# Query tiles beside the attention, DMA-turned keys and queries, two keys to a word for half the scores, routing by groups of tiles

## What was changed

- Queries: only tile 0 is made in set-up; tile t is made in the slots of the attention (normalised on DVE, turned and projected on TensorE, rounded on GpSimd) 11 units and more ahead of its first use. `qT` is a ring of three tiles, without the zero padding: a head's scores use 64 rows, the upper or the lower half. The square root of the first layer norm is a power on GpSimd.
- Keys and queries are turned by DMA transposes instead of TensorE and copies.
- Words: the first 1024 keys of a unit keep one byte to a word (8 blocks); the other 1024 are stored as bytes, two keys to a word (4 blocks). The DMA turns 12 blocks, and GpSimd unpacks the packed four into 8 blocks of bf16. Only the first half needs the 1024 taken off: 4 matmuls for 8. Values are laid out by even and odd keys to match. The words' ring turned is 6 deep for 4, and the head matmuls follow the scores by 8 steps for 6.
- Values are rounded and turned in the first slots of the attention, and `wp` scaled there.
- Routing runs once for tiles 0 to 5, 6 to 11, 12 to 14 and 15, with wide operations and larger gaps between the steps; roots are one power each on GpSimd, where Newton steps stood. The running count of the tokens of an expert is a sum of matmuls over the masks.
- Loads: tile 0 of x and the contexts' quarters come on their own; 20 experts' weights load during the attention, into the room of the set-up.

```diff
-        NB, NW, MR = 4, 3, 8
-        words = sb("words", [P, NW, T], U16)
-        pT = sb("pT", [P, NB, NT, P], F16)
...
+        QR = 3
...
+        q4 = sb("q4", [P, H, 4, HD], BF16)
+        qT = sb("qT", [P, QR, PAIRS, P], BF16)
...
+        NB, NW, NU, MR = 6, 3, 3, 8
+        WIDE, PACKED = NT // 2, NT // 4
+        CHUNKS = WIDE + PACKED
+        words = sb("words", [P, NW, CHUNKS * P], U16)
+        pT = sb("pT", [P, NB, CHUNKS, P], F16)
+        pU = sb("pU", [P, NU, PACKED, 2, P], BF16)
...
+        wide_bytes = words[:, :, 0:WIDE * P].bitcast(U8).rearrange("p b (t two) -> p b t two", two=2)
+        packed_bytes = words[:, :, WIDE * P:CHUNKS * P].bitcast(U8)
+        turned_bytes = pT[:, :, WIDE:CHUNKS, :].bitcast(U8).rearrange("p b c (q two) -> p b c two q", two=2)
+        turned = pT[:].bitcast(U16)
...
+        GROUPS = [range(0, 6), range(6, 12), range(12, LAST), range(LAST, NT)]
...
-        LAG_X, LAG_V = 3, 6
+        LAG_X, LAG_U, LAG_V = 3, 6, 8
...
+        def query_at(i):
+            if i == 0:
+                return 1
+            t = (i + 21) // H
+            return t if (i + 21) % H == 0 and 1 < t < NT else None
+        def query_issue(i):
+            t = (i + 9) // H
+            return t if (i + 9) % H == 0 and 0 < t < NT else None
+        SCATTERS = [[121 + 6 * n for n in range(6 * K)], [121 + 6 * n for n in range(6 * K)],
+                    [121 + 2 * n for n in range(3 * K)], [121 + 2 * n for n in range(K)]]
...
+        def keys_of(kt):
+            if kt < NT // 2:
+                return slice(kt * P, (kt + 1) * P)
+            c, two = divmod(kt - NT // 2, 2)
+            start = T // 2 + 2 * c * P + two
+            return slice(start, start + 2 * P - 1, 2)
...
+        def tensor_query(t):
...
+                ins = nc.tensor.transpose(half_b[:, c * P:(c + 1) * P], xh[:, c * P:(c + 1) * P], ident[:])
...
+                nc.tensor.matmul(half_b, xqT[:, c, :], wq[:, c, :], start=(c == 0), stop=False)
...
+            nc.tensor.matmul(half_b, ones[:], rows[:, 0:D], start=False, stop=True).then_inc(q_mm, 1)
...
         def tensor_setup():
+            query = tensor_query(0)
+            run_until(query, 11)
+            tensor_project_k(0)
+            run_all(query)
+            for n in range(1, NI):
+                tensor_project_k(n)
             tensor_project_v()
...
+            half = slice((h % 2) * P // 2, (h % 2 + 1) * P // 2)
-            return nc.tensor.matmul(out, qT[:, t, h, :], kT[:, h // 2, k0:k0 + 512], start=True, stop=True)
+            return nc.tensor.matmul(out, qT[half, t % QR, h // 2, :], kT[half, h // 2, k0:k0 + 512], start=True, stop=True)
...
+        def tensor_heads_wide(u):
             t, h = divmod(u, H)
             cols = slice(h * HD, (h + 1) * HD)
...
+            for kt in range(WIDE):
+                nc.tensor.matmul(bank(7)[:, cols], pT[:, u % NB, kt, :], v_int[:, kt, cols], start=(kt == 0), stop=False)
                 if kt % 2 == 0:
                     nc.tensor.matmul(bank(7)[:, cols], minus_offset[:], v_corr[:, kt // 2, cols], start=False, stop=False)
...
+        def tensor_heads_packed(u):
+            h = u % H
+            cols = slice(h * HD, (h + 1) * HD)
+            pe.wait_ge(p_unpacked, u + 1)
+            for c in range(PACKED):
+                for two in range(2):
+                    ins = nc.tensor.matmul(bank(7)[:, cols], pU[:, u % NU, c, two, :], v_int[:, WIDE + 2 * c + two, cols],
+                                           start=False, stop=(c == PACKED - 1 and two == 1))
+            ins.then_inc(heads_mm, 1)
...
+            for t in range(tiles[0]):
+                nc.tensor.matmul(ranks, ones_sq[:], mask[:, t:t + 1, :].broadcast_to([P, n, E]), start=(t == 0), stop=False)
+            pe.wait_ge(mask_out, g + 1)
+            ins = nc.tensor.matmul(ranks, before[:], mask[:, tiles[0]:tiles[-1] + 1, :].rearrange("p n e -> p (n e)"),
+                                   start=(tiles[0] == 0), stop=(n == 1))
+            for i, t in enumerate(tiles[:-1]):
+                ins = nc.tensor.matmul(ranks[:, (i + 1) * E:], ones_sq[:], mask[:, t:t + 1, :].broadcast_to([P, n - 1 - i, E]),
+                                       start=False, stop=(i == n - 2))
+            ins.then_inc(rank_mm, 1)
...
+        def vector_query(t):
...
+            nc.vector.tensor_scalar(xh[:], x_sb[:, t, :], mean_all[:, t, 0:1], rstd_all[:, t:t + 1],
+                                    ALU.subtract, ALU.mult).then_inc(x_normed, 1)
...
+            vstep(nc.vector.tensor_reduce(q_max[:], q_sb[:], AX.X, ALU.max, apply_absolute_value=True))
...
+            nc.vector.tensor_scalar(q_rec[:], q_rec[:], 0.25, None, ALU.mult).then_inc(q_scale, 1)
...
-            nc.scalar.activation(bytes_of[:, u % NW, half * (T // 2):(half + 1) * (T // 2), 0:1],
+            out = wide_bytes[:, u % NW, :, 0:1] if half == 0 else packed_bytes[:, u % NW, :].unsqueeze(2)
+            nc.scalar.activation(out,
                                  banks[:, b0:b0 + 2, :].rearrange("p m (n o) -> p (m n) o", o=1), ACT.Exp,
...
+        def gpsimd_query(t):
...
+            pstep(nc.gpsimd.tensor_tensor(q_sb[:], q_sb[:], q_rec[:].unsqueeze(2).broadcast_to([P, H, HD]), ALU.mult))
...
+            pstep(nc.gpsimd.tensor_scalar(q_sb[:], q_sb[:], 127.0, -127.0, ALU.min, ALU.max))
...
+            nc.gpsimd.tensor_scalar(q4[:, :, 0, :], q_sb[:], ROUND, ROUND, ALU.add, ALU.subtract).then_inc(q_hi, 1)
...
+            nc.gpsimd.tensor_copy(q4[:, :, 1, :], q4[:, :, 0, :]).then_inc(q_cut, 1)
...
+            nc.gpsimd.tensor_copy(q4[:, :, 2, :], q4[:, :, 0, :]).then_inc(q_cut, 1)
...
+        def gpsimd_unpack(u):
+            pool.wait_ge(p_turned[u % NB], 16 * (u // NB + 1))
+            pool.wait_ge(heads_mm, u - NU + 1)
+            nc.gpsimd.tensor_copy(pU[:, u % NU], turned_bytes[:, u % NB]).then_inc(p_unpacked, 1)
...
-                for _ in range(2):
-                    yield from newton(nc.gpsimd, pstep, v, r, t1)
...
+            nc.gpsimd.tensor_tensor(r, v, minus_half[:], ALU.pow).then_inc(rstd_out, 1)
...
+                ins = nc.gpsimd.tensor_tensor(score_e[:, t, :], w1[:, i, :], plus_half[:, 0:1].broadcast_to([P, E]), ALU.pow)
...
+            for m, at in enumerate(SCATTERS[g]):
+                t, k = tiles[m // K], m % K
+                yield from s.upto(at + n)
...
+            nc.sync.dma_start(x_sb[:, 0, :], x_rows[:, 0, :]).then_inc(x0_in, 16)
+            nc.sync.dma_start(wkv, io["wkv"].rearrange("(c p) d -> p c d", p=P)).then_inc(wkv_in, 16)
...
+            sync_query(0)
+            for n in range(NI):
+                sp.wait_ge(item_cut, n + 1)
+                for m in range(2):
+                    t = 2 * n + m
+                    nc.sync.dma_start_transpose(kT[:, :, t * P:(t + 1) * P],
+                                                k4[:, n % 2, m].rearrange("p h s d -> p (h s d)")).then_inc(item_turned[n % 2], 16)
...
+            nc.sync.dma_start_transpose(qT[:, t % QR], q4[:].rearrange("p h s d -> p (h s d)")).then_inc(q_turned[t % QR], 16)
...
-                    nc.sync.dma_start_transpose(pT[:, a % NB, :, :], word_f16[:, a % NW, :]).then_inc(p_turned[a % NB], 16)
+                    nc.sync.dma_start_transpose(turned[:, a % NB, :, :], words[:, a % NW, :]).then_inc(p_turned[a % NB], 16)
+                if query_issue(i) is not None:
+                    sync_query(query_issue(i))
+                if i >= 2 * H and i % 8 == 5 and asked < FIRST:
+                    sp.wait_ge(vsum_done, NT // 8)
+                    sync_weights(asked)
+                    asked += 1
```

More of the change, by code:

```diff
@@ L59, in upto, with __init__, start, slot @@
             yield
+class Beside:
+    def __init__(self):
+        self.running = []
+    def start(self, work):
+        self.running = [work] + self.running
+    def slot(self):
+        for work in self.running:
+            next(work, None)
+def run_all(work):
+    for _ in work:
+        pass
+def run_until(work, n):
+    for _ in range(n):
+        next(work)
 def build(nc, io):
@@ new lines, in build, with room_for @@
+        sv = sb("sv", [P, C])
+        minus_half = sb("minus_half", [P, 1])
+        plus_half = sb("plus_half", [P, 1])
+        taken = [0]
+        def room_for(words):
+            taken[0] += words
+            assert taken[0] <= ROOM
+            return arena[:, taken[0] - words:taken[0]]
+        k_row = room_for(D)[0:1]
+        wkv = room_for(C * 2 * D).rearrange("p (c d) -> p c d", c=C)
+        vT = room_for(C * T).rearrange("p (c t) -> p c t", c=C)
+        vTi = room_for(C * T // 2).bitcast(BF16).rearrange("p (c t) -> p c t", c=C)
@@ L137, in build @@
+        k4 = room_for(2 * 2 * H * 4 * HD // 2).bitcast(BF16).rearrange("p (b m h s d) -> p b m h s d", b=2, m=2, h=H, s=4)
+        quant, kfull = ([room_for(2 * D).rearrange("p (n h d) -> p n h d", n=2, h=H) for _ in range(2)] for _ in range(2))
         vs_hi = vT[0:2, 0, 0:D].bitcast(F16)
         vs_lo = vT[0:2, 1, 0:2 * D]
```

(247 more changed lines are left out.)

975 lines of the change are left out of this document (427 added, 548 removed).

## The program it belongs to

```python
# attention: B*N = 2048 queries, 2048 keys, H = 16, hd = 16
q = _fq_sym(q * scale, axis=-1)          # per query and head
k = _fq_sym(k, axis=-1)                  # per key and head
v = _fq_sym(v, axis=2)                   # per channel, over all keys
attn = softmax(einsum('bhqd,bhkd->bhqk', q, k), axis=-1)
attn = _fq_unsigned(attn, axis=-1)       # 0..255 of the row's maximum
out = einsum('bhqk,bhkd->bhqd', attn, v) # then @ Wp + bp
x = x + tanh(g_xattn) * out
# experts: E = 32, top 4, and one shared expert
logits = layernorm(x) @ router_w.T
scores = sqrt(softplus(logits))
_, idx = top_k(scores + expert_bias, 4)
out = sum over the chosen experts of share * down(silu(clip(gate)) * clip(up)) + shared
x = x + tanh(g_ffn) * out
```

## The kernel as it stood

| | |
|---|---|
| median of 3 runs | 1295.73 us (1291.76 to 1382.94) |
| profiled execution, its own time | 1297.78 us |
| profiled span | 1296.5 us, 27756 instructions |
| busy over the span | PE 1033.0 us, DVE 1002.9, ACT 801.3, POOL 553.6 |
| set-up (to the first maximum) | 0 to 158 us |
| attention (to the last tile's first addition to x) | 158 to 995 us |
| experts | 995 to 1296.5 us |
| granted TensorE clock, 80 to 120, 400 to 600, 1100 to 1296 us | 0.71, 0.96, 0.81 |
| DMA transposes of the words | 256, median 5.0 us to landing |
| hardware DMA queue | 558418 packets, 72.2% of 16 engines' span |
| moved over 400 to 600 us | 178 GB/s |

### Profiler output for the unedited kernel

One profiled execution on the slowest core, in us unless ns is written; L12 is line 12 of the kernel. 1 busy time (PEld: TensorE's weight loads), 2 busy tenths in 40 slices (PEclk: granted clock), 3 DMA queues, 4 the chain that ended last, 5 costly groups with the idle time before them and its releaser, 6 DMA issues. The chain is left out here.

```text
span 1296.5 us, 27756 instructions
## 1 busy us (share of the span) xinstructions
PE 1033.0 (80%) x9983; PEld 622.5 (48%) x9983; DVE 1002.9 (77%) x2226; ACT 801.3 (62%) x1455; POOL 553.6 (43%) x1387
## 2 busy tenths in 40 slices
PE   4888588979898897899888988887886389999700
PEld 2555334445454444454444544444444267888500
DVE  5667898988898897889878988888782677666743
ACT  0444578878787786788777887877773034555200
POOL 9153300343343343434433444344334165554476
PEclk9977799999999999999989999999896689999855
DMA  4000079999999999999999999999999035555344
GB/s 163 9 1 1 1 137 185 195 172 177 180 182 183 172 179 169 179 179 174 169 187 175 175 183 187 187 168 170 162 177 247 6 112 148 163 162 155 103 130 125
DMA packets 569083, 192.16 MB, mean 148 GB/s; under 512 B 540163, under 2 KB 558979, under 8 KB 568692
## 3 DMA queue, kind: packets, MB, share of 16 engines
q1 hardware_dynamic: 558418, 167.05, 72.2%
q0 software_dynamic: 9712, 20.95, 6.3%
q10 hardware_dynamic: 818, 2.39, 0.5%
HBM read 39.16 MB, written 16.96 MB: 43 GB/s over the span
## 5 line engine op out<-in xcount | busy, mean ns | idle before, releaser
L680 DVE TENSOR_REDUCE hmax<-banks 128x1 f32<-128x512 f32 x1024 | 653.2, 683 | 91.5 <-PE banks L406 88.2
L1077 ACT ACTIVATE words<-banks,nbias,sq 128x1024 uint8<-128x1024 f32 x512 | 614.9, 1205 | 167.5 <-DMA pT<-words 97.1
L406 PE MATMUL banks<-arena 128*128 128x512 bf16 x2048 | 564.0, 393 | 32.7 <-DVE hmax L680 23.7
L426 PE MATMUL banks<-arena,pT 128*128 128x16 bf16 x4096 | 231.1, 170 | 88.5 <-DMA pT<-words 88.3
L406 PEld LDWEIGHTS banks<-arena 128*128 128x128 bf16 x2048 | 166.0, 99 | 255.8 <-DVE hmax L680 166.0
L426 PEld LDWEIGHTS banks<-arena,pT 128*128 128x128 f16 x4096 | 211.2, 96 | 134.9 <-DMA pT<-words 113.9
L429 PE MATMUL banks<-v_corr,minus_offset 128*128 128x16 f16 x2048 | 202.2, 169 | 0.0
L429 PEld LDWEIGHTS banks<-v_corr,minus_offset 128*128 128x128 f16 x2048 | 167.5, 97 | 52.3 <-issue 5.4
L1213 POOL TENSOR_TENSOR nb_t<-umax,neg_sq 128x2 f32<-128x2 f32 x128 | 25.2, 197 | 312.1 <-DVE umax L685 282.6
L1323 POOL DMA_INDIRECT pT<-x_norm,v_corr x95 | 93.7, 987 | 68.4 <-PE banks L514 60.5
L1130 ACT ACTIVATE words<-words 128x128 f32<-128x128 f32 x111 | 34.3, 309 | 128.1 <-DVE words L954 128.1
(11 more groups left out here) (261 smaller groups left out, 1166.7 us busy)
## 6 DMA issues: line engine op xcount, KB each, us to landing
arena<-in_experts SPq DMA_DIRECT2D x33, 384.0 KB, 6.2
y_rows<-words SPq DMA_DIRECT2D x95, 128.0 KB, 1.8
pT<-words SPq DMA_TRANSPOSE x256, 5.0
x2T<-in_ctxT ACTq DMA_DIRECT2D x1, 2048.0 KB, 9.7
x_sb<-in_x SPq DMA_DIRECT2D x1, 2048.0 KB, 14.5
x_norm<-xn SPq DMA_DIRECT2D x16, 128.0 KB, 2.6
out_y<-x_sb SPq DMA_DIRECT2D x16, 128.0 KB, 2.5
pT<-x_norm,v_corr POOLq DMA_INDIRECT x95, 3.1
```

The source lines that it names most:

```text
L406: return nc.tensor.matmul(out, qT[:, t, h, :], kT[:, h // 2, k0:k0 + 512], start=True, stop=True)
L426: ins = nc.tensor.matmul(bank(7)[:, cols], pT[:, u % NB, kt, :], v_int[:, kt, cols], start=(kt == 0), stop=(kt == NT - 1))
L680: nc.vector.tensor_reduce(hmax[:, u % MR, m:m + 1], bank(j % 2), AX.X, ALU.max).then_inc(max_out, 1)
L1077: nc.scalar.activation(bytes_of[:, u % NW, half * (T // 2):(half + 1) * (T // 2), 0:1], banks[:, b0:b0 + 2, :].rearrange("p m (n o) -> p ( ...
```

## Forecast, written ahead of the run

DMA set the attention's pace before; DVE was next at 2.76 us a unit, taken as 3.0 with waits. 1296 - 83 (set-up) - 52 (attention) + 5 (experts) = 1166 us; likeliest 1155, range 1100 to 1220.

## On the chip

Slower: a run takes 12.6% more time than it did.

The changed kernel took 1459.52 us, median of 4 runs (1458.15 to 1461.14), against 1298.7 us before: a ratio of 1.126, 95% interval 1.120 to 1.132. It is slower by 161 us. The profiled execution took 1458.67 us, with a span of 1457.4 us.

The account below looks back on a forecast made before the run.

Parts of the forecast that it names:

- faster with 0.93: Whole kernel: chance 0.93 of faster by over 2%, 0.03 of within 2%, 0.04 of slower.
- Set-up, 83 us less: Set-up, ending at 158 us before: lighter key items and loads, no memset, bring first maxima near 75 us.
- With 12 blocks to turn for 16, the DMA stops being the limit: Attention: transposes fall from 3.22 to about 2.4 us a unit, leaving DVE next at 2.76 us.
- The unpacking cast on GpSimd, 1.6 us a unit: Attention: casting 1024 columns takes GpSimd about 1.6 us, from 0.29 us per 128, so it lands near 2.4 a unit.
- The way to slower that the forecast named: Attention: byte unpack costs over twice the estimate; 3.6 us of GpSimd a unit, 950 us attention, kernel 1330 us; slower: 0.04.
- PE loses 0.3 us of corrections and gains 0.1 of query matmuls: Attention, per unit: PE drops four of eight correction matmuls, about 0.3 us, and gains 0.1 us of query matmuls.
- GpSimd sheds 0.7 us of routing: Attention: GpSimd, busy 1.3 us a unit, sheds most of the routing, about 0.7 us, and gains the unpacking.
- shorter root chain: Experts' stage: a shorter root chain set against twelve scatters falling behind the attention; together plus 5 us.
- plus 5: Experts' stage, 301 us before: keeps weights, gathers and tiles; late scatters against the shorter root chain add 5 us.
- 3.0 us a unit and 785 us for the attention: Attention: with waits and port collisions 3.0 us a unit over 264 steps, about 785 us, 52 less.
- the forecast's own sum: Whole kernel: 1296 - 83 - 52 + 5 = 1166 us; likeliest put at 1155 as DVE may run closer to 2.76.

## Afterwards

### Why the prediction was wrong

Forecast were 1155 us (1100 to 1220) and faster with 0.93; measured were 1459.5 us, slower by 161. The main cause is the granted TensorE clock. The change drops the zero padding of the queries, so that a score matmul uses 64 of the 128 rows. With such matmuls TensorE ran at 0.50 (1.2 GHz) from 95 us to the end of the attention, though it was busy 197 of 200 us between 200 and 400 us; the kernel before ran its attention at 0.95. With the scores put back on 128 rows, and nothing else, the changed kernel took 1304.3 us, 155 less, at a clock of 1.00 from 200 to 400 us and of 0.93 over its attention; with 64-row scores put into the kernel before, and nothing else, that one took 1374.8 us for 1290.1, at 0.50 for nearly all of its attention. There the clock rose for 10 us, and a 64-row score matmul then took 383 ns, as much as one of 128 rows at full clock (382), where it takes 612 at 0.50. The second cause is the power on GpSimd: with a multiply in its place the changed kernel took 1375.1 us, 84 less. With both at once it took 1220.6 us, faster than before by 5.5%. A unit, below, is one tile of 128 queries with one head: eight score matmuls, four maxima and two exps; the attention has 256 of them.

Step by step:

- **Set-up, 83 us less: right in kind, 75 measured.** The forecast let the first maximum come at 75 us; it came at 82.7. The key items took 6 us each, as read. Behind them, from 70 to 82 us, DVE took eight maxima of the values, nearly each waiting for ACT's copy of a part of the projection; the forecast had moved the rounding of the values beside the attention and had no term for these, which stayed in front.
- **With 12 blocks to turn for 16, the DMA stops being the limit: right.** Its share fell from 1.05 to 0.70, and to 0.89 with 128-row scores at full clock.
- **The unpacking cast on GpSimd, 1.6 us a unit: it took 1.04 us.** The way to slower that the forecast named, GpSimd swamped by the unpacking, did not happen: the cast is 266 us over the whole kernel and GpSimd waits beside it.
- **PE loses 0.3 us of corrections and gains 0.1 of query matmuls: the step that failed.** It priced the matmuls by count and took the clock of before as given, so the scores going from 128 to 64 rows got no term. At one clock the height indeed costs nothing (383 and 382 ns at 1.00), but with 64 rows the clock went to 0.50 and the score matmul to 612 ns. PE became what the others wait for, a unit took 3.7 us (200 us for 215 / 4 units), and that added 153 us to the attention.
- **GpSimd sheds 0.7 us of routing: the second failure.** The new powers were read as a "shorter root chain" and got no price, though no row of the kernel before has a power in it. One of 128 x 32 takes 5.43 us where a multiply takes 0.24, and six stand in a row in an in-order queue. DVE's search for the top 4 experts waits for them with the maxima behind it, so they stopped DVE, PE and ACT for about 31 us, twice: 62 us of the attention, and 22 us of the experts' stage, whose forecast of plus 5 became plus 28. Without the powers it was plus 6.
- **3.0 us a unit and 785 us for the attention: right where the attention is undisturbed, mis-sized as an average.** (264 steps of 3.0 us are 792.) With both causes taken away a unit took 2.98 us from 200 to 450 us, but 3.5 us beside the rounding of the values and 3.4 us beside a group's routing. The stage was 830 us, not 785. These 45 us, some 40 of them in such slower stretches, were seen in the windows and not isolated by a run. They, and 9 us of set-up (84.4 us in this kernel), are why even this kernel took 1220.6 us, at the upper end of the range and not at 1155: the forecast's own sum was 1166, and 1166 + 45 + 9 is 1220.

The sum, from the stages: 1296.5 - 75 (set-up) + 153 (clock) + 62 (powers) - 7 (what is left of the change in the attention) + 22 (powers) + 6 (experts) = 1457.5, against a span of 1457.4.

The Trainium skill, page "TensorE: Matmul & The Clock Gate", part 1, says that the clock follows how busy the PE has been and lists 2.4 GHz for the busy state. By that the changed kernel, 197 of 200 us busy, should have run at the upper level; the trace shows 0.50, and the two runs on the height of the scores show what busy time leaves out. The measurement decides.

### What to carry to other kernels

Before a matmul's contraction is cut from 128 rows to fewer, ask what the clock will do: zero rows that look like waste kept TensorE's clock at 0.95 here, and dropping them doubled the time of a column. Read the granted clock beside PE's busy time in every stage, for a PE that is busy 197 of 200 us at 0.50 looks like an engine at its limit. An operation that no row of the old profile has (here a power on GpSimd, 5.4 us for 32 columns) gets a measured price before it goes into an in-order queue that others wait on; a saving of many small instructions is worth nothing if one long one stands in their place.

### What the runs showed of the hardware that was not expected

A busy PE at half clock: 64-row bf16 score matmuls kept the granted clock at 0.50 in two different kernels (but for two stretches of some 10 us in one of them), and 128-row ones in the same places gave 1.00 and 0.98 (200 to 400 us). Zeros in the other 64 rows did nearly as well as data: the kernel before pads with zeros (0.98), the changed kernel with 128-row scores had a second head's numbers there (1.00). Heights other than 64 and 128 were not tried. Nor does a run tell what it is about the 64-row scores that keeps the clock down: the rows left empty, two of them running at once (below), or their turns with the 128-row matmuls of the values all come with the same edit.

64-row matmuls in opposite halves overlap. In the kernel after, where the scores for the maximum of one unit stand between those for the exp of another unit of the other half, the timeline of PE and of its weight loads shows:

```profile
302.64 1.20 PE L470 MATMUL banks<-arena,qT 64*128 64x512 bf16 x4
```

```profile
302.63 0.13 PEld L470 LDWEIGHTS banks<-arena,qT 64*128 64x128 bf16 x3
```

```profile
303.04 0.80 PE L470 MATMUL banks<-arena,qT 64*128 64x512 bf16 x2
```

Three loads in 0.13 us (0.33 us with 128 rows), and four matmuls in 1.20 us, of which the last two (the last of these rows) start 0.40 us and more behind the first. A column costs about one clock cycle: the means of 612 ns at 0.50 and 382 ns at 1.00 differ by 230 ns, and 512 cycles take 427 ns at 1.2 GHz and 213 at 2.4, which differ by 213. So two matmuls of 512 columns went through in the time of one; four one behind another would be 4 x 427 = 1.7 us at 1.2 GHz. This is the likely reason why half the clock did not double a unit: 3.5 us with 64 rows in the kernel before, against 3.1 us without them, where moreover the DMA set the pace. In the 10 us at full clock that the kernel before with 64-row scores had, four of them took 0.61 us; with 128 rows at full clock, in the changed kernel, four took 1.04:

```profile
484.89 0.61 PE L407 MATMUL banks<-arena 64*128 64x512 bf16 x4
```

```profile
302.94 1.04 PE L470 MATMUL banks<-arena,qT 128*128 128x512 bf16 x4
```

So the halves would be worth 0.4 us for four scores if the clock stayed up; at 0.50 they gained nothing (1.20 us). The page "TensorEngine Tiling (Array Packing)" of the Trainium skill, Key Properties, states that tiles of the array can load and multiply in parallel; the trace agrees.

The power on GpSimd goes by the column: 0.58 us for one, 2.79 for 15, 5.43 for 32, about 0.16 us for each further one. Timeline of GpSimd in the kernel after:

```profile
6.80 0.58 POOL L1228 TENSOR_TENSOR rstd_all<-rstd_all,minus_half 128x1 f32<-128x1 f32 x1
...
77.01 2.79 POOL L1228 TENSOR_TENSOR rstd_all<-rstd_all,minus_half 128x15 f32<-128x15 f32 x1
```
